# A six-layer decoder in fp32: the order of ScalarE's and VectorE's copies inside a step

## The diff under test

Inside a step, ScalarE's order becomes: filler, exponentials of head A, q_hi, exponentials of head B, attention copy of pair s-1, turned half. Before, the attention copy of pair s-1 was the first thing of step s+1, behind the turned half, and q_hi came behind both heads' exponentials. VectorE takes q_lo, and the layer-norm moments where there are any, before its turned half and before the reciprocal of head B.

```diff
             def steps(seg, final=False):          # ScalarE
                 for s in seg.steps:
-                    if s > seg.steps[0] and not (final and s > STEPS + 1) and not (seg.plan is WARM and s == STEPS + 1):
-                        take_att(seg, s - 2)
                     heads = not (final and s >= STEPS - 1)
                     f = seg.plan.get(s, ("",))
                     if f[0] and f[0] not in RESIDUAL + ("v",):
                         take(seg.filler(f), f, seg.layer, turns=seg.turn(f) if f[0].startswith("norm") else 0)
                     if heads:
                         exps(seg, s + 1, 0)
-                        exps(seg, s + 1, 1)
                     if not (final and s >= STEPS - LEAD):
                         take_q(seg, s + LEAD)
+                    if heads:
+                        exps(seg, s + 1, 1)
+                    if not (final and s > STEPS) and not (seg.plan is WARM and s == STEPS):
+                        take_att(seg, s - 1)
                     if not (final and s >= STEPS):
                         take_turned(seg, s)
                     for e in behind(s) if final else []:
                         stage(*e)
-                if not final:
-                    take_att(seg, seg.steps[-1] - 1)
...
                     if f and f[0] != "mlp_down":   # VectorE
                         summed = add(seg, f)
+                    if not (final and s >= STEPS - LEAD):
+                        take_q(seg, s + LEAD)
+                    normed = f in seg.normed
+                    if normed:
+                        dve.wait_ge(*summed)
+                        moments(f[1])
                     if turns:
                         take_turned(seg, s)
                     if heads:
                         invert(seg, s + 1, 1)
-                    normed = f in seg.normed
-                    if normed:
-                        dve.wait_ge(*summed)
-                        moments(f[1])
-                    if not (final and s >= STEPS - LEAD):
-                        take_q(seg, s + LEAD)
```

## What the kernel has to compute

```python
def _mha(s, t, kv_w, q_w, o_w, o_b, mask):
    k, v = jnp.split(s @ kv_w, 2, axis=-1)
    k, v, q = (_heads(k), _heads(v), _heads(t @ q_w))
    scores = jnp.einsum('bhqd,bhkd->bhqk', q, k) * D ** (-0.5)
    scores = jnp.where(mask[:, None] == 0, jnp.float32(-1e9), scores)
    attn = jax.nn.softmax(scores, axis=-1)
    o = jnp.einsum('bhqk,bhkd->bhqd', attn, v)
    return o.transpose(0, 2, 1, 3).reshape(t.shape[0], t.shape[1], H * D) @ o_w + o_b

def step(t, p):
    tn = _ln(t, norm_g, norm_b);  t = _mha(tn, tn, skv, sq, sow, sob, tgt_mask) + t
    tn = _ln(t, norm_g, norm_b);  t = _mha(src, tn, ckv, cq, cow, cob, src_mask) + t
    tn = _ln(t, pg, pb);          t = t + (jax.nn.relu(tn @ w1 + b1) @ w2 + b2)
    return (t, None)
```

## The kernel as it stood

| | |
|---|---|
| median of 3 runs | 1927.15 us (1922.92 to 1928.17) |
| profiled execution: time / span | 1923.94 us / 1922.1 us |
| TensorE (PE) busy | 1710.1 us, 89% |
| VectorE (DVE) busy | 1455.7 us, 76% |
| ScalarE (ACT) busy | 1313.6 us, 68% |
| GpSimd (POOL) busy | 925.3 us, 48% |
| granted TensorE clock | 0.983 |
| chain that ended last | PE 41%, ACT 24%, DVE 17%, issue 16%, POOL 1% |

### One profiled run, no edit

One profiled execution on the slowest core, in us unless ns is written; L12 is line 12 of the kernel. 1 busy time (PEld: TensorE's weight loads), 2 busy tenths in 40 slices (PEclk: granted clock), 3 DMA queues, 4 the chain that ended last, 5 costly groups with the idle time before them and its releaser, 6 DMA issues.

```text
span 1922.1 us, 59091 instructions
## 1 busy us (share of the span) xinstructions
PE 1710.1 (89%) x18680; PEld 1334.1 (69%) x18680; DVE 1455.7 (76%) x5605; ACT 1313.6 (68%) x4530; POOL 925.3 (48%) x1933
## 2 busy tenths in 40 slices
PE   4898899899988999998989988989898999999986
PEld 3676677677667777666777667767676777777764
DVE  5778877778887778877777887768887778876754
ACT  2676776667777666777767777667677767777752
POOL 2444555444555444555544455544455545444522
PEclk7999999999999999999999999999999999999997
DMA  6100100000010010010010010010010000000000
GB/s 170 35 2 2 48 2 2 23 29 2 14 35 2 2 50 2 2 47 2 2 50 3 2 47 2 2 50 2 2 47 2 2 15 2 2 2 2 2 2 11
DMA packets 52979, 34.69 MB, mean 18 GB/s; under 512 B 21552, under 2 KB 50096, under 8 KB 51888
## 3 DMA queue, kind: packets, MB, share of 16 engines
q1 hardware_dynamic: 52656, 30.64, 5.9%
HBM read 30.11 MB, written 0.52 MB: 16 GB/s over the span
## 4 chain that ended last, share of the span: by engine, by line
PE 41%; ACT 24%; DVE 17%; issue 16%; POOL 1%; DVEq 0%; DMA 0%; ACTq 0%; SPq 0%; POOLq 0%
ACT probs L774 15%; PE proj L571 8%; PE scores L509 7%; DVE scores L896 7%; PE turned L549 5%; PE q_ps L534 5%; PE out_ps L590 4%; ACT q_hi L793 3%; ACT probsT L782 3%; PE proj L615 3%; PE proj L644 3%; PE proj L639 2%; DVE min_u L896 2%; ACT attT L787 2%; PE proj L606 1%
## 5 line engine op out<-in xcount | busy, mean ns | idle before, releaser
L1151 POOL TENSOR_SCALAR probs<-probs,row_inv 128x256 f32<-128x256 f32 x1536 | 712.0, 480 | 800.6 <-DVE row_inv L906 798.9
L774 ACT ACTIVATE probs<-scores,min_u 128x256 f32<-128x256 f32 x1536 | 708.3, 474 | 367.2 <-DVE min_u L896 367.0
L896 DVE CUSTOM_DVE_ANT_0 scores<-scores,neg_self 128x256 f32<-128x256 f32 x768 | 306.7, 451 | 35.8 <-PE scores L509 26.8
L896 DVE CUSTOM_DVE_ANT_0 scores<-scores,neg_cross 128x256 f32<-128x256 f32 x768 | 303.9, 454 | 24.0 <-PE scores L509 19.4
L774 ACT ACTIVATION_READ_ACCUMULATOR probs<-scores,min_u 128x1 f32 x1536 | 314.5, 205 | 0.0
L911 DVE COPY probsT<-turned 128x512 f32<-128x512 f32 x384 | 260.5, 678 | 32.6 <-PE turned L549 28.3
L549 PE MATMUL turned<-ident,probs 64*128 64x64 f32 x6144 | 274.7, 229 | 0.0
L917 DVE TENSOR_TENSOR q_lo<-q_ps,q_hi 128x256 fp32r<-128x256 f32 (+1 forms) x384 | 213.4, 556 | 75.1 <-ACT q_hi L793 58.0
L906 DVE RECIPROCAL row_inv<-row_sum 128x2 f32<-128x2 f32 x768 | 125.7, 164 | 184.3 <-ACT probs L774 174.4
L549 PEld LDWEIGHTS turned<-ident,probs 64*128 64x128 f32 x6144 | 222.1, 139 | 46.6 <-issue 0.7
L782 ACT ACTIVATE probsT<-turned 128x512 f32<-128x512 f32 x384 | 237.2, 618 | 1.6 <-PE turned L549 1.6
(11 more groups left out here) (182 smaller groups left out, 3308.7 us busy)
## 6 DMA issues: line engine op xcount, KB each, us to landing
w_qkv<-in_sa_kv SPq DMA_DIRECT2D x6, 1024.0 KB, 5.8
w_qkv<-in_sa_q SPq DMA_DIRECT2D x6, 512.0 KB, 3.8
w_o<-in_sa_ow SPq DMA_DIRECT2D x6, 512.0 KB, 4.2
cw<-in_ca_qT SPq DMA_DIRECT2D x6, 512.0 KB, 6.3
cw<-in_ca_ow SPq DMA_DIRECT2D x6, 512.0 KB, 7.2
cw<-in_ca_kvT SPq DMA_DIRECT2D x24, 128.0 KB, 4.4
w_up<-in_ff_w SPq DMA_DIRECT2D x6, 256.0 KB, 2.8
w_down<-in_ff_w SPq DMA_DIRECT2D x6, 256.0 KB, 3.1
```

What stands on the lines that cost most here:

```text
L774: e = nc.scalar.activation(probs[:, slot, r, :], scores[:, score_bank(s, j), r, :], ACT.Exp, bias=min_u[:, slot, r:r + 1], scale=-1.0, acc ...
L896: d = nc.vector.tensor_tensor_reduce(out=scores[:, score_bank(s, j), r, :], in0=scores[:, score_bank(s, j), r, :], in1=neg_cross[:, b, :] ...
L1151: g = nc.gpsimd.tensor_scalar(probs[:, slot, r, :], probs[:, slot, r, :], row_inv[:, slot, r:r + 1], 1.0, ALU.mult, ALU.mult)
```

## On the chip

The edit saved 6.2% of the run time.

| | before | after |
|---|---|---|
| median | 1925.97 us (4 runs, 1922.92 to 1928.17) | 1806.99 us (4 runs, 1802.59 to 1810.83) |
| profiled span | 1922.1 us | 1800.8 us |
| TensorE busy | 1710.1 us, 89% | 1702.9 us, 95% |
| VectorE busy | 1455.7 us, 76% | 1401.0 us, 78% |
| ScalarE busy | 1313.6 us, 68% | 1323.9 us, 74% |

The ratio is 0.9383, with a 95% interval of 0.9357 to 0.9408: 119 us less, where 70 us were forecast. The granted clock is the same, so it explains nothing.

What follows compares the result with a forecast made beforehand. The prediction took a loop through TensorE and ScalarE as the limit; of waits of 35.8 + 20.1 + 37.9 = 93.8 us it counted three quarters, about 70 us: 1927 - 70 = 1857 us, range 1815 to 1898 us (8 in 10).

Steps and rivals of the forecast that it cites:

- the loops: In the layers, a loop through TensorE (89% busy) and ScalarE was named as the limit, not one engine alone.
- the 93.8 us of waits: TensorE's waits: 35.8 + 20.1 us for the attention copy ahead of norm and v fillers, 37.9 us for q_lo ahead of queries.
- three quarters: Share of TensorE's 93.8 us of waits counted as recovered, about 70 us, given TensorE's busy floor and VectorE's limit.
- VectorE becomes the limit in its fullest steps: VectorE, newly ordered q, turned, second reciprocal, would limit its fullest steps; no separate size was given.
- The early attention copy: ScalarE's copy directly follows the attention matmuls, some 0.4 us earlier than before, and is hidden behind the scores.
- the wait for q_ps should mostly go: TensorE's 37.9 us wait ahead of the queries, until VectorE has taken q_lo, would mostly go.
- The way to the slower side: Late head B exponentials and normalised probabilities: 0.1 us in each of 384 steps, nothing won, 1965 us; chance of slower 0.06.

## Afterwards

### Why the prediction was wrong: the direction and the loops were right, the sum of the waits was too small

**The main cause** of the 119 us is the place of ScalarE's attention copy, which frees the PSUM bank that the next filler overwrites. Moved alone it took the kernel from 1927.12 to 1852.77 us; put back alone in the changed kernel it cost 71.8 us (1878.80 against 1806.99 us). TensorE's waits for this copy fell from 70.7 to 13.8 us. The second part is VectorE's q_lo ahead of its turned copy: with VectorE's order alone put back, the kernel took 1843.38 us, 36.4 us more. ScalarE's earlier q_hi gives 25.6 us alone and 9.4 us beside the moved attention copy, but VectorE's order depends on it: without it the kernel took 2006.24 us.

**The step that failed: the 93.8 us of waits that the forecast's sum started from.** It took TensorE's waits for the attention copy ahead of two kinds of filler (35.8 and 20.1 us) and for q_lo (37.9 us). Those fell by 75.7 us, and 70 had been taken, so what it took from these rows was right in size. Left out were the attention-copy waits of other operations (14.8 us, now 1.5) and the idle time ahead of fillers that the profile calls issue (32.9 us, now 0.8): together 45 us that went away. The idle time called issue belongs to the same loop. In the kernel before, an attention copy ended at 1152.51 and the MLP filler that needs its bank began at 1152.62:

```profile
1152.08 0.43 ACT L787 ACTIVATE attT<-proj 128x256 f32<-128x256 f32 x1
...
1152.62 0.36 PE L639 MATMUL proj<-tn_hi,up_hi 128*128 128x256 f32 x1 [0.46 <-issue]
```

The runs say the same: the issue waits ahead of fillers were 32.9, 26.3 and 25.7 us in the three kernels with the copy behind the turned half, and 6.2, 2.4 and 0.8 us in three with it in front; in a fourth with it in front, where only ScalarE's q_hi was put back and VectorE stalled, they were 12.3 us. With these rows the sum starts from 141.5 us, and three quarters of that would have been 106 us, or 1821 us. The share was low too: 121.1 of the 141.5 us went, 86%.

**"VectorE becomes the limit in its fullest steps": right of those steps, but they cost little.** That was part of the reason to count only three quarters. In the changed kernel, five of the six layers have four stretches each, of 8.5 to 12.6 us, around a residual add and a layer norm's moments, in which the last chain has no piece of TensorE's. It goes round through VectorE and ScalarE, as in this part of it (start us, us, what):

```profile
720.50 0.68 DVE q_lo L916
721.18 0.24 DVE bn L971 x2
...
721.49 0.14 DVE probsT L910
...
722.08 0.15 DVE row_inv L905
```

VectorE's copy of q_lo, the moments (bn), the turned half and head B's reciprocal stand there one behind the other, in the order that the prediction named. But the four stretches together are 41.8 us of a layer, and TensorE was busy for 38.1 of them: some 4 us of its time in a layer. In most of the rest TensorE's own work sets the pace: it has 80% of the whole chain, with v steps of 4.62 us and no gap. VectorE's share of the chain fell from 17% to 8%, and its waits for the scores matmuls rose from 46.2 to 123.9 us. The Trainium skill (Perfetto Trace Analysis, Identifying the Most-Contended Engine) says that matmul busy time is not a good measure of how close TensorE is to its roofline, and names the weight loads' busy share as one of two better ones. The rows agree that the two shares differ: the weight loads were busy 69% of the span before and 74% after, where the matmuls went from 89% to 95%.

**The early attention copy: right.** It was forecast 0.4 us earlier and hidden behind the scores matmuls; in the step around 704 us of the changed kernel it starts 0.27 us after its matmuls, where it started 0.60 us after them in the step around 1012 us of the kernel before, so 0.33 us earlier, and it ends 0.26 us before the last scores matmul does.

**"With q_hi and q_lo earlier, the wait for q_ps should mostly go": right, 37.9 to 5.8 us.** Both places were needed. With ScalarE's order alone changed the wait stayed at 46.6 us, since q_lo stood behind a reciprocal that waits for head B's exponentials; with only ScalarE's q_hi left late it stayed at 35.9 us.

**The way to the slower side, that q_hi delays head B's exponentials and VectorE's second reciprocal waits behind q_lo and the turned copy: real, and small.** It shows as 8.3 us of new waits of TensorE for normalised probabilities, in 17 places, where 0.1 us in each of 384 steps had been feared. q_hi's place alone doesn't bring it: with q_hi early and VectorE's order as before, these waits were 0.0 us, whether the attention copy was moved (1843.38 us) or not (1901.50 us). They came only in kernels with VectorE's new order.

What stays open: no run shows each idle time called issue to be a wait for the attention copy; that is inferred from how they went and came with its place. VectorE's layer-norm moments moved together with q_lo, and were not separated from it. VectorE's new order on the kernel before, with both of ScalarE's moves undone, wasn't tried.

### What to carry to other kernels

When a tuned loop passes through several engines, list every wait of the limiting engine that one buffer can cause, whatever name stands beside it: idle time called issue ahead of an instruction that needs the buffer belongs to the sum when the copy's end lies just before it. In an engine's fixed order, put the copy that frees a shared PSUM bank first as soon as its data is there, and the one whose result is wanted a step later behind it. A consumer may be moved forward on one engine only if its producer moves with it on the other: here the same VectorE order was worth 36 us with q_hi early, and cost 153 us (2006.24 against 1852.77 us) with q_hi late.

### What the runs showed that was not expected

An instruction put too early in an engine's order can cost far more than TensorE's own waits for its result: with only ScalarE's q_hi put back, 442.8 us of VectorE's idle time at q_lo became 199 us of kernel time, while the waits for q_lo itself on TensorE were only 35.9 us. Much of the rest stood under other names: against the changed kernel TensorE's waits for normalised probabilities rose by 57.2 us (65.5 against 8.3), those for the attention copy by 31.7 us (45.5 against 13.8), and its busy time for the same instructions by 62.3 us (1765.2 against 1702.9). Why the busy time grew is open.
